# A sum over nodes in which 3 of 19 tiles are multiplied in float32 instead of in three bf16 parts

## The edit

The first 16 of a unit's 19 tiles are still split into three bf16 parts; the last 3 stay whole, and TensorE multiplies them in float32 with float32 one-hots, adding to the first 49 columns of the same PSUM row. The two differences on VectorE cover 16 tiles instead of 19. VectorE makes the one-hots of 13 tiles instead of 14, and ScalarE those of 6 instead of 5: six squares, then one Relu call for the 3 bf16 tiles and another for the 3 float32 tiles. In every second unit the float32 tiles come first in TensorE's order.

```diff
--- before.py
+++ after.py
@@ -633,7 +633,8 @@
 
     UNIT = HT // 2 * CAP // P
     SHARE = P // (HT // 2)
-    WIDE = 14
+    WIDE = 13
+    THIRDS = 16
     UNITS = 2 * LO
     RING = 3
     RB = 3
@@ -661,9 +662,10 @@
     one_row, cum = sb("one_row", [1, P], F16), sb("cum", [1, LO * HT], F16)
     cap_row, stream_row = sb("cap_row", [1, P], BF16), sb("stream_row", [1, HT, LO], BF16)
     node_iota, node_iota_t = sb("node_iota", [P, P], BF16), sb("node_iota_t", [P, P, WIDE], BF16)
-    hot_last = sb("hot_last", [P, RING, UNIT - WIDE, P], BF16)
+    hot_last = sb("hot_last", [P, RING, THIRDS - WIDE, P], BF16)
+    hot_single = sb("hot_single", [P, RING, UNIT - THIRDS, P])
     unit_keys = sb("unit_keys", [P, RING, WIDE], BF16)
-    parts_in = sb("parts_in", [P, RING, 3, UNIT, MW])
+    parts_in = sb("parts_in", [P, RING, 2 * THIRDS + UNIT, MW])
     target = sb("target", [P, 2, HT], I32)
     ztype, adapt, adapt_cw = sb("ztype", [TE, 2, HT]), sb("adapt", [TE, 2, HT]), sb("adapt_cw", [TE, 2, HT])
     gate = sb("gate", [TE, 2, HT, H + 1])
@@ -752,7 +754,8 @@
                 sp.wait_ge(unit_mm, u - RING + 1)
             j = u // 2
             for n in range(HT // 2):
-                sp.dma_start(parts_in[n * SHARE:(n + 1) * SHARE, u % RING, 0, :, :].rearrange("p t f -> p (t f)"),
+                sp.dma_start(parts_in[n * SHARE:(n + 1) * SHARE, u % RING, 2 * THIRDS:2 * THIRDS + UNIT, :]
+                             .rearrange("p t f -> p (t f)"),
                              msg_tab[u % 2 * (HT // 2) + n][j * CAP:(j + 1) * CAP, :].rearrange("(p t) f -> p (t f)", p=SHARE)
                              ).then_inc(unit_in[u % RING], 16)
 
@@ -908,15 +911,21 @@
         for u in range(UNITS):
             j, s = u // 2, u % 2
             t.wait_ge(nodes_hot, u + 1)
-            t.wait_ge(last_nodes_hot, u + 1)
+            t.wait_ge(last_nodes_hot, 2 * u + 2)
             t.wait_ge(low_ready, u + 1)
             if s == 0 and j >= 2:
                 t.wait_ge(agg_read, j - 1)
-            for i in range(UNIT):
-                part = parts_in[:, u % RING, :, i, :].bitcast(BF16).rearrange("p k (f two) -> p k f two", two=2)
-                m = t.matmul(ps_row[:, j % 2, 0:3 * (H + 1)].rearrange("p (k f) -> p k f", k=3),
-                             hot_nodes[:, u % RING, :, i] if i < WIDE else hot_last[:, u % RING, i - WIDE, :], part[:, :, 0:H + 1, 1], start=(s == 0 and i == 0),
-                             stop=(s == 1 and i == UNIT - 1))
+            single, thirds = list(range(THIRDS, UNIT)), list(range(THIRDS))
+            for i in thirds + single if s == 0 else single + thirds:
+                if i < THIRDS:
+                    part = parts_in[:, u % RING, 0:3 * THIRDS, :].rearrange("p (k t) f -> p k t f", k=3)[:, :, i, :].bitcast(
+                        BF16).rearrange("p k (f two) -> p k f two", two=2)
+                    m = t.matmul(ps_row[:, j % 2, 0:3 * (H + 1)].rearrange("p (k f) -> p k f", k=3),
+                                 hot_nodes[:, u % RING, :, i] if i < WIDE else hot_last[:, u % RING, i - WIDE, :],
+                                 part[:, :, 0:H + 1, 1], start=(s == 0 and i == 0), stop=(s == 1 and i == THIRDS - 1))
+                else:
+                    m = t.matmul(ps_row[:, j % 2, 0:H + 1], hot_single[:, u % RING, i - THIRDS, :],
+                                 parts_in[:, u % RING, 2 * THIRDS + i, 0:H + 1], start=False, stop=False)
             m.then_inc(unit_mm, 1)
 
     def scalar(a):
@@ -1021,20 +1030,23 @@
             a.wait_ge(unit_in[u % RING], 64 * (u // RING) + 64)
             if u >= RING:
                 a.wait_ge(nodes_hot, u - RING + 1)
-            a.activation(unit_keys[:, u % RING, :], parts_in[:, u % RING, 0, 0:WIDE, MW - 1], ACT.Copy
+            a.activation(unit_keys[:, u % RING, :], parts_in[:, u % RING, 2 * THIRDS:2 * THIRDS + WIDE, MW - 1], ACT.Copy
                          ).then_inc(keys_sb, 1)
             if u >= 1:
-                a.wait_ge(last_nodes_hot, u)
+                a.wait_ge(last_nodes_hot, 2 * u)
             for i in range(WIDE, UNIT):
                 m = a.activation(off_node[:, i - WIDE, :], node_iota[:, :], ACT.Square,
-                                 bias=parts_in[:, u % RING, 0, i, MW - 1:MW], scale=-1.0)
+                                 bias=parts_in[:, u % RING, 2 * THIRDS + i, MW - 1:MW], scale=-1.0)
             m.then_inc(nodes_off, 1)
             a.wait_ge(nodes_off, u + 1)
             if u >= RING:
                 a.wait_ge(unit_mm, u - RING + 1)
             a.activation(hot_last[:, u % RING, :, :].rearrange("p t k -> p (t k)"),
-                         off_node[:, :, :].rearrange("p t k -> p (t k)"), ACT.Relu, bias=ones[:, :], scale=-1.0
-                         ).then_inc(last_nodes_hot, 1)
+                         off_node[:, 0:THIRDS - WIDE, :].rearrange("p t k -> p (t k)"), ACT.Relu, bias=ones[:, :],
+                         scale=-1.0).then_inc(last_nodes_hot, 1)
+            a.activation(hot_single[:, u % RING, :, :].rearrange("p t k -> p (t k)"),
+                         off_node[:, THIRDS - WIDE:UNIT - WIDE, :].rearrange("p t k -> p (t k)"), ACT.Relu,
+                         bias=ones[:, :], scale=-1.0).then_inc(last_nodes_hot, 1)
 
     def vector(v):
         v.memset(hid[2 * H:2 * H + 1, :, :], 1.0)
@@ -1170,7 +1182,8 @@
             if u >= RING:
                 v.wait_ge(low_ready, u - RING + 1)
                 v.wait_ge(unit_mm, u - RING + 1)
-            whole, rest, low = (parts_in[:, u % RING, k, :, :].rearrange("p t f -> p (t f)") for k in range(3))
+            low, rest, whole = (parts_in[:, u % RING, k * THIRDS:k * THIRDS + THIRDS, :].rearrange("p t f -> p (t f)")
+                                for k in range(3))
             v.tensor_tensor(rest, whole, upper(whole), ALU.subtract).then_inc(rest_ready, 1)
             v.wait_ge(keys_sb, u + 1)
             v.tensor_tensor(hot_nodes[:, u % RING, :, :], node_iota_t[:, :, :],
```

## What the kernel has to compute

```python
gate = jax.nn.silu(edge_attr @ W1.T + b1) @ W2.T + b2
gate = gate + adapt_logit
cw = jnp.where(distances < CUTOFF, 0.5 * (jnp.cos(jnp.pi * distances / CUTOFF) + 1.0), 0.0)
mj = node_mult[dst]
msg = gate * h[dst] * (cw * mj)[:, None]
agg = jax.ops.segment_sum(msg, src, num_segments=N)
tot = jax.ops.segment_sum(mj, src, num_segments=N)
agg = agg / jnp.clip(tot, 1e-08, None)[:, None]
# then a layer norm, and in the second layer
# five steps of a normalized segment_sum over the edges
```

## Baseline

| | |
|---|---|
| median of 3 runs | 3437.58 us (3437.5 to 3439.73) |
| the profiled execution's own time | 3441.1 us |
| its span | 3439.3 us |
| mean granted TensorE clock | 0.899 |
| TensorE matmuls busy | 2712.7 us (79%) |
| VectorE busy | 2601.0 us (76%) |
| ScalarE busy | 2079.8 us (60%) |
| GpSimd busy | 1652.7 us (48%) |
| first and last start of a matmul of the last sum | 2298.7 and 2638.5 us |

### Its profile

How to read it: one execution, slowest core, us unless ns; L and a number is a source line. 1 busy time by engine, 2 the same in 40 slices (tenths; PEclk the granted TensorE clock), 3 DMA queues, 4 the chain that set the end, 5 groups by cost and what they waited for, 6 DMA issues and landing times. The chain is left out here.

```text
span 3439.3 us, 81603 instructions
## 1 busy us (share of the span) xinstructions
PE 2712.7 (79%) x18523; PEld 1854.2 (54%) x18523; DVE 2601.0 (76%) x9570; ACT 2079.8 (60%) x4987; POOL 1652.7 (48%) x1677
## 2 busy tenths in 40 slices
PE   2337888888787777788887788757775499999999
PEld 1225556665555555556665555546664266666666
DVE  6749999999999999999999999979998611111110
ACT  1038888888888888888888888867775000000000
POOL 4427777777777777777777777750000000000000
PEclk9769999999999999999999999975555699999999
DMA  9955544444444544544444444435453476666765
GB/s 289 413 154 119 119 117 120 121 117 122 116 122 117 121 119 116 123 116 121 119 120 120 117 122 115 114 97 143 143 147 92 188 281 246 275 252 245 283 249 198
DMA packets 364716, 552.64 MB, mean 161 GB/s; under 512 B 177474, under 2 KB 336371, under 8 KB 351600
## 3 DMA queue, kind: packets, MB, share of 16 engines
q1 hardware_dynamic: 266975, 442.64, 43.1%
q10 hardware_dynamic: 43797, 60.81, 5.1%
q0 software_dynamic: 53856, 48.03, 4.5%
HBM read 410.00 MB, written 141.24 MB: 160 GB/s over the span
## 5 line engine op out<-in xcount | busy, mean ns | idle before, releaser
L772 POOL DMA_INDIRECT msg_tab<-msg,target x1600 | 1566.0, 979 | 508.6 <-issue 376.3
L838 PE MATMUL ps_rows<-window,dst_t 128*128 128x168 bf16 x4800 | 459.4, 253 | 306.8 <-DVE msg L1090 304.5
L1818 PE MATMUL ps_prop<-chunk,y_parts 125*96 125x504 fp8e4 (+1 forms) x3000 | 622.4, 367 | 0.0
L942 ACT ACTIVATE gate<-ps_gate,adapt_cw,edge_cols 125x48 f32<-125x48 f32 x1600 | 517.1, 398 | 126.7 <-DVE adapt_cw L1126 105.5
L838 PEld LDWEIGHTS ps_rows<-window,dst_t 128*128 128x128 bf16 x4800 | 378.6, 105 | 362.8 <-DVE msg L1090 358.2
L1114 DVE TENSOR_SCALAR code_hot<-code_iota,code_in 128x400 bf16<-128x400 f16 x1800 | 517.5, 323 | 0.0
L1818 PEld LDWEIGHTS ps_prop<-chunk,y_parts 125*96 125x96 f16 x3000 | 361.2, 123 | 237.2
L1846 DVE TENSOR_TENSOR t<-ps_node,yn 125x192 f32<-125x192 f32 (+1 forms) x65 | 22.7, 350 | 586.8 <-PE ps_node L1796 586.8
L1120 DVE SCALAR_TENSOR_TENSOR junk_z<-free_idx,ztype,ps_rows 125x119 bf16<-125x119 f32 x1600 | 459.7, 334 | 0.2 <-DVE ztype L1102 0.2
L1830 ACT ACTIVATE sums_t<-ps_prop 96x500 f32<-96x500 f32 (+1 forms) x65 | 36.9, 567 | 697.6 <-PE ps_prop L1818 697.6
L868 PE MATMUL ps_count<-code_hot,hi_hot 128*128 128x400 bf16 x1800 | 411.1, 337 | 6.3 <-DVE code_hot L1114 4.5
(11 more groups left out here) (237 smaller groups left out, 4166.4 us busy)
## 6 DMA issues: line engine op xcount, KB each, us to landing
chunk<-counts SPq DMA_DIRECT2D x55, 3150.0 KB, 10.0
dst_keys<-dst_rows SPq DMA_DIRECT2D x200, 250.0 KB
hi_keys<-hi_rows SPq DMA_DIRECT2D x200, 244.1 KB
parts_in<-msg_tab SPq DMA_DIRECT2D x400, 118.8 KB, 2.5
counts<-slab ACTq DMA_DIRECT2D x200, 200.0 KB
attr<-in_edge_attr_dram SPq DMA_DIRECT2D x200, 156.2 KB
msg_tab<-zeros SPq DMA_DIRECT2D x24, 1225.0 KB, 29.9
msg_tab<-msg,target POOLq DMA_INDIRECT x1600
```

The source lines that it names most:

```text
L772: p.indirect_dma_start(msg_tab[i], bass.IndirectOffsetOnAxis(ap=target[:, par, i:i + 1], axis=0), msg[:, par, i, :], None).then_inc(scatte ...
L838: m = t.matmul(ps_row[:, g, GW * (i % RB):GW * (i % RB + 1)], dst_t[:, par, TE * i:TE * i + P], window[:, par, k, :], start=(k == 0), stop ...
L942: m = a.activation(gate[:, par, i, 0:H], ps_gate[0:TE, H * i:H * i + H], ACT.Identity, bias=adapt_cw[:, par, i:i + 1], scale=cw_c[:, bass. ...
L1818: m = t.matmul(ps[0:2 * H, n % BANKS, 0:w], y_parts[:, s % 2, j, :], source[:, :, j, :], start=(j == 0), stop=(j == LO - 1))
```

## Timing with the edit

About level: a run takes 0.36% more time than it did.

The changed kernel takes 3448.43 us (median of 9 runs, 3446.3 to 3457.11) against 3437.58 us before (median of 9, 3431.06 to 3441.85). The ratio is 1.0036 with a 95% interval of 1.0026 to 1.0046: 11 us slower.

A forecast was written before the change was run, and what follows sets the result against it. VectorE was taken to bound the last sum at 3.42 us a unit; afterwards ScalarE and TensorE in turn would set about 3.20 us. Over 100 units that saves 22 us, giving 3416 us, range 3402 to 3436 us.

The forecast's parts named there:

- VectorE sets the pace: In the last sum before the change: VectorE busy 97%, 3.3 us of work in each 3.42 us unit, plus a short wait.
- VectorE's saving: Per unit of the last sum: 0.16 us off each of two differences, 0.07 us off one-hots, leaving about 2.9 us.
- ScalarE's work: Per unit of the last sum: 2.6 us, plus 0.31 us for a sixth square and about 0.2 us for Relu: 3.1 us.
- The float32 matmuls: On TensorE at 1.2 GHz: three at 0.45 us add 1.35 us to sixteen bf16 matmuls' 1.97 us, 3.3 us a unit.
- The forecast mixture of the two levels: TensorE's clock in the last sum: partly 1.2 GHz (3.3 us a unit), partly 2.4 GHz (about 1.7 us).
- The way to the other side that was named: TensorE stays at 1.2 GHz, float32 matmuls cost 0.55 us or more with gaps: pace 3.6 us, near 3455 us; slower 0.12.

## Looking back

### Why the prediction was wrong

The prediction was 3416 us with a range of 3402 to 3436 us, and the chance of a slower kernel was put at 0.12. Measured were 3448.43 us against 3437.58 us before.

**The main cause of the measured outcome.** The last sum has three buffers, and a load waits for the matmuls of the unit three before it. Load, preparation on VectorE and ScalarE, matmuls and the next load of the same buffer form a closed lap, and three units pass in one lap: it took 10.24 us before, which is 3.41 us a unit, and 10.59 us after, 3.53 us a unit. The change put 0.40 us on TensorE's part of the lap (2.50 to 2.90 us) and took almost nothing off the part before it (3.54 to 3.47 us). One hundred units at 0.11 us more are the 11 us that were lost. That the number of buffers held the pace back is shown by two runs: with a fourth buffer the same changed kernel took 3405.29 us, about 41 us less, and the kernel before took 3419.32 us, 15 us less. That TensorE's part counts although TensorE has idle time is shown by a third: with the three float32 matmuls left out the kernel took 3418.28 us, about 29 us less, although TensorE had been idle for a fifth of the stage.

**The step that failed: "VectorE sets the pace".** The prediction read this from a busy share of 97% and the idle rows, and then replaced the pace of 3.42 us by the work of the next busiest engine, 3.1 to 3.3 us. It had no term for the load or for the buffers at all. The rows it rested on did show the sign: of VectorE's wait before its first difference, 15.0 us in all, 14.6 us ended with the landing of a load. ScalarE, with a quarter of its time free, waited for landings too, 73.9 us in 290 us. Two limits stood close together. VectorE's own work gave 3.22 us (the pace of the kernel before with a fourth buffer). The lap without the 0.3 us for which a landed unit waited for a busy VectorE would be about 9.9 us, or 3.3 us a unit, an estimate from the same trace. The measured 3.41 us lies above both, as the waits of the one add to the other. VectorE's work was a part of the lap too, but a saving on it counts there only by a third, and only as far as ScalarE is ready as early.

The Trainium skill, page "Perfetto Trace Analysis", section "Optimization Strategy", says that a gap which keeps repeating on the engine that should be saturated can mean there is no room for the next tile, and names the buffer count. The traces agree: VectorE's waits for landings, 12.6 us from 2300 to 2590 us before, were 45.3 us in the same stretch after the change and 0.2 us with a fourth buffer.

**VectorE's saving was nearly right in size and hardly counted.** The forecast was 0.16 us for each difference and 0.07 us for the one-hots. The differences went from 1143 to 989 ns. The 0.07 us for the one-hots did not come: 1083 ns for 14 tiles, 1084 ns for 13. From the start of its first difference to the end of its second, VectorE needed 2.89 us instead of 3.20 us. But the unit is ready when both engines are done. VectorE's results stood ready 3.15 us after the landing instead of 3.54 us, while ScalarE's, with six squares and two Relu calls, came at 3.47 us instead of 2.60 us. Of the 0.39 us by which VectorE was ready earlier, 0.32 us were given back on ScalarE. With one tile's one-hots moved back from ScalarE to VectorE the kernel took 3440.35 us, about 6 us less, though its interval overlaps that of the changed kernel.

**ScalarE's work was sized right.** The forecast was 3.1 us a unit; in the changed kernel with four buffers, where ScalarE is busy 99% of the time and is the limit, the pace was 3.04 us. This is even below the 3.2 us that the prediction wanted, and three buffers did not let it come.

**The float32 matmuls were sized nearly right at the lower clock, and put in the wrong place.** The forecast was 0.45 us each at 1.2 GHz. A unit took up to 3.46 us with them and 2.16 us without them at that clock: 0.43 us each. At 2.4 GHz (granted clock 1.00) the whole unit took 2.01 us, where 1.7 us were forecast. The forecast mixture of the two levels came too: the granted clock was 0.67 after and 0.52 before. But the prediction treated this as work that is hidden as long as a unit takes less than the pace. In a lap TensorE's time counts although it is hidden: with the float32 matmuls left out, TensorE's mean part fell by 0.74 us and the mean lap by 0.82 us, a third of which is the gain of a unit.

**The way to the other side that was named did not happen.** It had TensorE kept at 1.2 GHz with float32 matmuls of 0.55 us or more, and 3455 us. The kernel got slower, to a pace of 3.52 us, with float32 matmuls of 0.43 us and a clock that rose. A slower kernel had been allowed for, but by another way than the one it took.

### What to carry to other kernels

Where a ring of buffers closes a chain, write down the lap: load, preparation, use, next load. Add up the parts without any waiting, divide by the number of buffers and set it beside the work of the busiest engine. The pace can't be below either, and where the two stand close it lies above both, as in the kernel before: 3.41 us, against 3.22 us of VectorE's work and an estimated 3.3 us of the lap. A busy share of 96% did not tell this. Moving work from the busiest engine to two that were a quarter idle made this kernel slower, because their parts lie on the lap. Here a fourth buffer was worth 15 us to the kernel before and about 41 us to the changed one.

### What the runs showed of the hardware

The first of the four loads of a unit lands a median of 2.3 us after its issue and the others 2.5 to 2.6 us after theirs, but the unit is complete only 4.0 us after the first issue. SyncE issues them one after another, the last one 1.3 us after the first; in the lap shown above the four issues span 1.70 us. The time to landing that the profile gives for one load (a median of 2.5 us) is therefore not the time to landing of a unit.

TensorE's granted clock in the stretch from 2300 to 2590 us was 0.50 without the float32 matmuls (TensorE busy 192.66 of 290 us), 0.68 in the changed kernel (233.71 us) and 0.79 with four buffers (234.30 us). So the units with more work on TensorE were not all at 1.2 GHz: their time on it ranged from 2.01 to 3.46 us, where without the float32 matmuls it was 2.16 us each time.

The comparison that makes VectorE's one-hots took 1083 ns for 128x1792 elements (14 tiles side by side in the innermost dimension) and 1084 ns for 128x1664 (13 tiles); back at 14 tiles in the changed kernel it took 1086 ns. The differences, in contrast, got shorter almost in proportion, 1143 to 989 ns for 950 and 800 elements. Whether the odd count of tiles is the reason was not tried.
